# Four recurrent and attention layers in one pipeline: where the LSTM's input pair is split in its slot

## The chip, the cores and the metric

The kernel runs on one core of a Trainium2 chip. The time is that of the device for one launch, in microseconds (us). Before the change, the median of 3 runs is 761.23 us (760.56 to 763.19). The engines are called by their short names in the profile: PE is TensorE (matmuls), PEld its weight loads, DVE is VectorE, ACT is ScalarE, POOL is GpSimd, and SP is the engine that only issues transfers here.

## The reference

The input x has 64 sequences of 64 steps with 256 features, and there is one condition vector per sequence. Four layers follow each other, each added to its input:

```
x = x + rnn0(x)        # h = tanh(h @ Wh + x_t @ Wx + b), 64 steps, h starts from the condition
x = x + attention(x)   # 16 heads; each step looks at itself, its two neighbours and the condition
x = x + lstm(x)        # a = x_t @ Wx + b + h @ Wh ; i, f, o = sigmoid, g = tanh
                       # c = f * c + i * g ; h = o * tanh(c)
x = x + rnn3(x)        # as rnn0, with its own weights
```

Everything is float32. Where the products with an input don't hang on a recurrence (the attention's projections and x_t @ Wx of the LSTM), the kernel splits each operand into a rounded part (hi) and the rest (lo) and adds three fast products, hi·hi + hi·lo + lo·hi.

## The kernel before

All four layers run at once, as a pipeline over 80 slots. In slot s the first RNN does step s, and each later stage works on an older step: the keys on s-2, the scores on s-4, the mixing on s-6, the turned attention output on s-7, the output projection from s-10 on, the LSTM's input projection (GATE_X) on s-12, the LSTM's recurrence (LSTM) on s-14, and the last RNN (RNN3) on s-16. The first stages run out of steps from slot 64 on, so the last slots hold less and less work: keys end with slot 65, scores with 67, mixing with 69, the turned output with 70.

Each engine has one instruction stream, written out by hand in a loop over the slots, and engines meet at semaphores. An instruction that waits holds up everything behind it on its engine. The order of the calls in the source is thus the order of the work.

Work of stages that take two steps at a time (a pair, 128 columns) is done in every second slot. The LSTM's input is such a stage: in even slots, `split_x2(i)` on ScalarE rounds the pair's input, `x2_hi = X` (L389), and `split_x2(i)` on VectorE takes the rest, `x2_lo = X - x2_hi` (L624). TensorE's `project_gates` (L829 to L831, six matmuls of 128x512) reads both, in this slot and in the next. Its result goes through the bank `ps_k`, which the keys use too: ScalarE first copies out the keys (L446), then writes the gate bias into it (`seed_gate_x`, L398), and after the matmuls copies the result out (`keep_gate_x`, L407, twice). Then `seed_gates` (L384) puts it into the LSTM's bank for the next slot, and `keep_h2` (L436) hands the new h to TensorE.

The input pair comes from `add_attention` (L698) on VectorE, once for four steps, at the end of slots 11, 15, 19 and so on. Both pairs of these four steps hang on it: the first is split in the slot right after (12, 16, ..., 72), the second two slots later (14, 18, ..., 74). ScalarE's wait is `act.wait_ge(x2_done, i // 2 + 1)`.

The LSTM step of a slot is a chain over three engines. TensorE's `lstm_step` (L808), ScalarE's `lstm_gates` (L427), VectorE's `lstm_cell` (L596, L598, L602), ScalarE's `lstm_tanh_c` (L431), VectorE's `lstm_hidden` (L607), TensorE's `turn_lstm` (L815), ScalarE's `keep_h2` (L436). On ScalarE the keys (L446) and the seed of `ps_k` (L398) stand behind L431. When the keys are copied out, SP issues a transfer that moves them between partitions (L232), and VectorE's `products` (L668) of the same slot waits for it to land.

VectorE's attention work stands between these: `normalise` (L629 to L637), `weigh` (L647), `products` (L668), `sum_products` (L675), then `split_att` (L691) and `add_lstm` (L704). GpSimd mixes the heads (L308 to L318) and adds the first and the last layer (L326, L332).

Of the kernel before, what the change touches and what calls it, by code (L numbers as in the profile page):

```python
# [30 lines left out]
GATE_X = 12  # L31
# [6 lines left out]
def sequence_stack_kernel(nc, x_in, cond_in, cond2_in, gate_bias_in, rnn_bias_in, rnn_half_bias_in, q_bias_in, k_bias_in, v_bias_in, out_bias_in,  # L38
# [5 lines left out]
    with ctx:  # L44
# [120 lines left out]
        def wait(eng, semaphore, value):  # L165
            if value > 0:
                eng.wait_ge(semaphore, value)

        def step_of(slot, offset):
            t = slot - offset  # L170
            return t if 0 <= t < T else None
# [5 lines left out]
        def pair_columns(i):  # L177
            return columns(2 * i, 2)
# [10 lines left out]
        def alone(slot):  # L189


            which = [l for l, _ in layers(slot)]
            return which[0] if len(which) == 1 else None
# [9 lines left out]
        def width(slot):  # L203
            return D if alone(slot) is None else P
# [147 lines left out]
        def _(act):  # L352
            def rnn_tanh_step(slot):
                if slot == 0:
                    act.wait_ge(zeroed, 1)
                act.wait_ge(rnn_mm, slot + 1)
                w = width(slot)
                nc.scalar.activation(rows[:, 0:w], ps_rnn[:, 0:w], ACT.Tanh).then_inc(rnn_tanh, 1)  # L358

            def seed_rnn(slot):  # L360

                if slot == 0:
                    act.wait_ge(primed, 1)
                    act.wait_ge(ld_half_bias, 16)
                if slot == RNN3:
                    act.wait_ge(ld_bias, 16)
                wait(act, rnn_tanh, slot)
                l = alone(slot)
                b = rnn_bias[:] if l is None else rnn_half_bias[:, l]
                nc.scalar.activation(ps_rnn[:, 0:width(slot)], b, ACT.Copy).then_inc(rnn_seeded, 1)  # L370

            def seed_queries(u):
                if u == 0:
                    act.wait_ge(primed, 2)
                    act.wait_ge(ld_q_bias, 16)
                wait(act, prod_done, u)
                nc.scalar.activation(ps_q[:], q_bias[:, u % 2], ACT.Copy).then_inc(q_seeded, 1)
# [8 lines left out]
            def split_x2(i):  # L386
                act.wait_ge(x2_done, i // 2 + 1)
                wait(act, gate_x_mm, 2 * i)
                nc.scalar.activation(x2_hi[:], X[:, :, pair_columns(i)], ACT.Copy).then_inc(x2_hi_done, 1)  # L389
# [31 lines left out]
            def exponentials(i):  # L421
                act.wait_ge(shifted, i + 1)
                nc.scalar.activation(weight[:], weight[:], ACT.Exp, scale=float(HEAD_DIM) ** -0.5).then_inc(exp_done, 1)
# [83 lines left out]
            for slot in range(SLOTS):  # L507
                rnn_tanh_step(slot)
                if slot + 1 < SLOTS:
                    seed_rnn(slot + 1)  # L510
                u = step_of(slot, SCORES)
                if u is not None:
                    seed_queries(u)
                u = step_of(slot, MIX)
                if u is not None and u % 2 == 0:
                    exponentials(u // 2)
                t = step_of(slot, LSTM)
                if t is not None:
                    lstm_gates(t)
                v = step_of(slot, GATE_X)  # L520
                if v is not None and v % 2 == 0:
                    split_x2(v // 2)
                keep_hidden(slot)
                if slot == 0:
                    split_w(wk_hi[:], stage_k, ld_wk, wk_hi_done)
                if t is not None:
                    lstm_tanh_c(t)
                u = step_of(slot, KEYS)
                if u is not None:
                    keep_keys(u)  # L530
                v = step_of(slot, GATE_X)
                if v is not None and u is not None:
                    seed_gate_x(v)
                i = pair_ended(slot)
                if i is not None:
                    split_xd(i)
                u = step_of(slot, TURN)
                if u is not None:
                    split_att(u)
                if v is not None:  # L540
                    keep_gate_x(v)
                v = step_of(slot, LSTM - 1)
                if v is not None:
                    seed_gates(v)
                if t is not None:
                    keep_h2(t)
                v = step_of(slot + 1, GATE_X)
                if v is not None and step_of(slot + 1, KEYS) is None:
                    seed_gate_x(v)
                i = pair_ended(slot)  # L550
                if i is not None:
                    split_q(i)
                if slot == 1:
                    split_w(wq_hi[:], stage_q, ld_wq, wq_hi_done)
                if slot == 3:
                    act.wait_ge(ak_done, 2)
                    pad(0, slice(0, N))
                if slot == 4:
                    for k in range(KT):
                        split_w(wo_by_k(wo_hi)[:, k], stage_o[k], ld_wo, wo_hi_done, KT)  # L560
                if slot == 5:
                    for h, ps in enumerate((ps_att, ps_o)):
                        keep_relay_turned(h, ps)
                if slot == 6:
                    keep_relay_out()
                    double_wx()
                if slot == 10:
                    double_wh()
                    double_gate_bias()
                if slot == T + 1:  # L570
                    act.wait_ge(mix_done, T - RING + 2)
                    pad(PAIRS, slice(N, 2 * N))

        @block.vector
        def _(dve):
# [45 lines left out]
            def split_x2(i):  # L621
                dve.wait_ge(x2_hi_done, i + 1)
                wait(dve, gate_x_mm, 2 * i)
                nc.vector.tensor_tensor(x2_lo[:], X[:, :, pair_columns(i)], x2_hi[:].bitcast(f32),  # L624
                                        ALU.subtract).then_inc(x2_lo_done, 1)
# [81 lines left out]
            nc.vector.memset(score[:], 0.0)  # L707
            nc.vector.memset(cell[:], 0.0).then_inc(zeroed, 1)
            for slot in range(SLOTS):
                t = step_of(slot, LSTM)  # L710
                if t is not None:
                    lstm_cell(t)
                u = step_of(slot, 0)
                if u is not None:
                    add_rnn0(u)
                if slot == 0:
                    split_w(wk_lo[:], stage_k, wk_hi[:], wk_hi_done, wk_lo_done)
                if t is not None:
                    lstm_hidden(t)
                v = step_of(slot, GATE_X)  # L720
                if v is not None and v % 2 == 0:
                    split_x2(v // 2)
                u = step_of(slot, MIX)
                if u is not None:
                    if u % 2 == 0:
                        normalise(u // 2)
                    weigh(u)
                i = pair_ended(slot)
                if i is not None:
                    split_xd(i)  # L730
                u = step_of(slot, SCORES)
                if u is not None:
                    products(u)
                    sum_products(u)
                    if u % 2 == 1:
                        shift_scores(u // 2)
                u = step_of(slot, TURN)
                if u is not None:
                    split_att(u)
                if t is not None:  # L740
                    add_lstm(t)
                if slot == 6:
                    split_w(wx_lo[:].rearrange("p k h g -> p k (h g)"), stage_x,
                            wx_hi[:].rearrange("p k h g -> p k (h g)"), wx_hi_done, wx_lo_done)
                if slot == 1:
                    split_w(wq_lo[:], stage_q, wq_hi[:], wq_hi_done, wq_lo_done)
                if slot == 3:
                    set_relay_keys()
                if slot == 4:
                    dve.wait_ge(wo_hi_done, KT)  # L750
                    for k in range(KT):
                        split_w(wo_by_k(wo_lo)[:, k], stage_o[k], wo_by_k(wo_hi)[:, k], wo_hi_done, wo_lo_done)
                    set_relay_values()
                c, last = divmod(slot - OUT - 1, CHUNK)
                if last == 0 and 0 <= c < CHUNKS:
                    add_attention(c)
# [250 lines left out]
```

## Time and profile before

| | |
|---|---|
| median of 3 runs | 761.23 us (760.56 to 763.19) |
| the profiled execution, its own time | 758.01 us |
| its span, first to last instruction | 756.1 us |
| PE busy | 694.9 us, 92% |
| DVE busy | 589.1 us, 78% |
| ACT busy | 448.9 us, 59% |
| POOL busy | 420.1 us, 56% |
| mean granted clock of TensorE | 0.983 of full speed |

Busy is the time in which an engine had an instruction of the program in work. Matmuls overlap in the pipeline of TensorE, so a busy PE is not one at its peak. "idle before" in a row is the time that the engine stood still right before that instruction, and what follows the arrow is what ended it. A row's duration on VectorE or ScalarE is a little longer than the distance to the next start, since the next instruction starts before the last has drained: such distances are taken from one start to the next.

### The profile page before, as it was taken

How to read it: one execution, taken by the hardware profiler on the slowest of the kernel's cores; microseconds unless marked ns; L12 is line 12 of the kernel's file. 1: busy time of each engine (PE TensorE's matmuls, PEld its weight loads, DVE VectorE, ACT ScalarE, POOL GpSimd, SP SyncE). 2: the span in 40 equal slices, each digit the busy share in tenths (PEclk: the TensorE clock that was granted, in tenths of full speed). 3: DMA queues.
4: the chain of work that ended last, by engine and by line, in shares of the span. 5: the costliest groups of instructions: out<-in, count | busy, mean ns of one | idle time of the engine just before them, and what ended most of it. 6: DMA issues, size and time to landing. Idle time of an engine off the chain costs nothing.

```text
span 756.1 us, 12927 instructions
## 1 busy us (share of the span) xinstructions
PE 694.9 (92%) x4222; PEld 477.0 (63%) x4222; DVE 589.1 (78%) x965; ACT 448.9 (59%) x1025; POOL 420.1 (56%) x452
## 2 busy tenths in 40 slices
PE   4797889999999999999999999999999999887875
PEld 2565667666676767576666767676766667564532
DVE  1389998888889798888888897988888888884221
ACT  3435456666667575766666675757666666655453
POOL 0018876566657566656666565766556665554001
PEclk9899999999999999999999999999999999999999
DMA  8533111001112021211111120212111111000000
GB/s 326 187 87 118 36 36 29 22 22 43 43 29 57 15 55 30 55 29 36 36 43 43 31 55 16 56 29 56 29 36 37 42 29 43 15 15 2 14 1 29
DMA packets 21474, 36.10 MB, mean 48 GB/s; under 512 B 3488, under 2 KB 11296, under 8 KB 20768
## 3 DMA queue, kind: packets, MB, share of 16 engines
q1 hardware_dynamic: 21408, 35.27, 17.1%
q8 instruction: 35, 0.57, 0.3%
q14 instruction: 31, 0.25, 0.1%
HBM read 14.29 MB, written 4.19 MB: 24 GB/s over the span
## 4 chain that ended last, share of the span: by engine, by line
PE 68%; DVE 11%; ACT 10%; issue 7%; DMA 3%; POOL 1%; SPq 0%; DVEq 0%; ACTq 0%; POOLq 0%
PE ps_lstm L808 14%; PE ps_k L829 7%; PE ps_k L831 7%; PE ps_k L830 6%; PE ps_rnn L779 4%; PE ps_o L829 4%; PE ps_o L830 4%; PE ps_o L831 4%; PE ps_rnn L786 3%; PE ps_q L829 3%; PE ps_q L830 3%; PE ps_q L831 3%; ACT gate_x L407 3%; PE ps_att L871 2%; PE ps_hid L797 2%
## 5 line engine op out<-in xcount | busy, mean ns | idle before, releaser
L308 POOL TENSOR_TENSOR att<-relay_weight,relay_d 128x512 f32<-128x512 f32 x64 | 68.3, 1066 | 115.9 <-DVE relay_weight L635 108.4
L808 PE MATMUL ps_lstm<-lstm_wh,h 128*64 128x512 f32 x512 | 122.4, 599 | 10.0 <-ACT h L436 7.7
L668 DVE TENSOR_TENSOR weighing<-ps_q,key 128x1536 f32<-128x1536 f32 (+1 forms) x84 | 113.4, 1370 | 8.2 <-DMA key<-key 4.3
L313 POOL TENSOR_TENSOR weighing<-weighing 128x512 f32<-128x512 f32 x64 | 86.0, 1344 | 58.0 <-DVE weighing L647 58.0
L647 DVE TENSOR_TENSOR weighing<-ps_w,key 128x1536 f32<-128x1536 f32 (+1 forms) x84 | 113.4, 1369 | 1.1
L675 DVE TENSOR_REDUCE score<-weighing 128x24 f32<-128x1536 f32 x64 | 112.2, 1753 | 2.2
L407 ACT ACTIVATE gate_x<-ps_k 64x512 f32<-64x512 f32 x128 | 75.9, 593 | 63.7 <-PE ps_k L831 62.9
L318 POOL TENSOR_TENSOR att<-weighing 128x512 f32<-128x512 f32 x64 | 83.8, 1309 | 9.5 <-POOL weighing L315 0.4
L315 POOL TENSOR_TENSOR weighing<-weighing,att 128x512 f32<-128x512 f32 x64 | 82.2, 1285 | 0.0
L358 ACT ACTIVATE rows<-ps_rnn 128x256 f32<-128x256 f32 (+1 forms) x80 | 27.1, 339 | 88.1 <-PE ps_rnn L786 87.6
L596 DVE SCALAR_TENSOR_TENSOR gates<-gates,cell 128x128 f32<-128x128 f32 x64 | 20.9, 326 | 73.3 <-ACT gates L427 73.2
L779 PE MATMUL ps_rnn<-rnn_w,X 128*64 128x256 f32 (+1 forms) x640 | 75.4, 358 | 0.4 <-ACT ps_rnn L370 0.4
L829 PE MATMUL ps_o<-att_hi,wo_hi 128*128 128x256 f32 x256 | 74.4, 290 | 0.0
L808 PEld LDWEIGHTS ps_lstm<-lstm_wh,h 128*64 128x64 f32 x512 | 33.7, 136 | 63.0 <-issue 37.7
L292 POOL TENSOR_TENSOR xd<-X,cond 128x256 f32<-128x256 f32 x32 | 23.6, 739 | 87.6 <-DVE X L613 87.6
L830 PE MATMUL ps_o<-att_lo,wo_hi 128*128 128x256 f32 x256 | 71.7, 280 | 0.0
L831 PE MATMUL ps_o<-att_hi,wo_lo 128*128 128x256 f32 x256 | 71.5, 279 | 0.0
L786 PE MATMUL ps_rnn<-rnn_w,hid 128*64 128x256 f32 (+1 forms) x640 | 71.1, 345 | 0.0
L829 PE MATMUL ps_k<-wx_hi,x_hi 128*128 128x512 f32 x128 | 56.9, 444 | 12.5 <-DVE x_lo L624 9.2
L332 POOL TENSOR_TENSOR X<-X,hid 128x128 f32<-128x128 f32 x64 | 31.4, 490 | 55.4 <-ACT hid L418 55.4
L797 PEld LDWEIGHTS ps_hid<-identity,rows 128*128 128x128 f32 x128 | 14.2, 141 | 70.2 <-issue 52.0
L829 PE MATMUL ps_k<-wk_hi,xd_hi 128*128 128x512 f32 x128 | 56.2, 439 | 0.0
(110 smaller groups left out, 1666.7 us busy)
## 6 DMA issues: line engine op xcount, KB each, us to landing
key<-key SPq DMA_DIRECT2D x128, 128.0 KB, 2.2
out<-X SPq DMA_DIRECT2D x16, 256.0 KB, 2.5
X<-x_in SPq DMA_DIRECT2D x10, 256.0 KB, 3.0
rnn_w<-rnn_in SPq DMA_DIRECT2D x2, 512.0 KB, 5.0
key<-wk_in SPq DMA_DIRECT2D x1, 1024.0 KB, 6.0
weighing<-wq_in SPq DMA_DIRECT2D x1, 1024.0 KB, 9.1
lstm_wh<-wv_in SPq DMA_DIRECT2D x1, 1024.0 KB, 12.3
X<-x_in SPq DMA_DIRECT2D x1, 1024.0 KB, 14.3
```

The lines of the kernel that those rows point to most:

```text
L313: nc.gpsimd.tensor_tensor(mix[:, 0], mix[:, 0], mix[:, 1], ALU.add).then_inc(mix_pair, 1)
L318: nc.gpsimd.tensor_tensor(att[:, u % 2], mix[:, 0], mix[:, 2], ALU.add).then_inc(att_done, 1)
L407: last = nc.scalar.activation(gate_x[g * N:(g + 1) * N, (2 * i + s) % 3], ps_k[s * N:(s + 1) * N], ACT.Copy)
L647: last = nc.vector.tensor_tensor(by_head(mix[:, j:j + n]), w.unsqueeze(2).broadcast_to([P, n * HH, HEAD_DIM]), by_head(key[:, h, a:a + n]) ...
L668: last = nc.vector.tensor_tensor(prod[:, j:j + n], ps_q[:].unsqueeze(1).broadcast_to([P, n, HALF]), key[:, h, a:a + n], ALU.mult)
L675: nc.vector.tensor_reduce(score[:, u % 2, 0:J].rearrange("p j h -> p (j h)"), by_head(prod[:]), AX.X, ALU.add).then_inc(summed, 1)
L779: nc.tensor.matmul(ps_rnn[r, cols], X[:, k, columns(t)], rnn_w[layer][:, 0, k, w], start=False, stop=False, skip_group_check=True)
L786: last = nc.tensor.matmul(ps_rnn[r, cols], hid[:, (slot + 1) % 2, k, layer * N:(layer + 1) * N], rnn_w[layer][:, 1, k, w], start=False, st ...
L808: last = nc.tensor.matmul(ps_lstm[half * N:(half + 1) * N], h2[:, k], lstm_wh[:, k, half], start=False, stop=(k == KT - 1), skip_group_che ...
L829: nc.tensor.matmul(dst, s_hi, m_hi, start=start, stop=False, skip_group_check=True)
L830: nc.tensor.matmul(dst, s_hi, m_lo, start=False, stop=False, skip_group_check=True)
L831: return nc.tensor.matmul(dst, s_lo, m_hi, start=False, stop=stop, skip_group_check=True)
```

## The change

Both halves of the split move to the beginning of the slot's work. On ScalarE, `split_x2` now stands behind the RNN's tanh and seed and ahead of the seed of the queries, the exponentials and the LSTM's gates. On VectorE it is now the slot's first call, ahead of the LSTM's cell. Nothing else moves, and on TensorE, GpSimd and SP the streams are as before.

```
--- before.py
+++ after.py
@@ -508,6 +508,9 @@
                 rnn_tanh_step(slot)
                 if slot + 1 < SLOTS:
                     seed_rnn(slot + 1)
+                v = step_of(slot, GATE_X)
+                if v is not None and v % 2 == 0:
+                    split_x2(v // 2)
                 u = step_of(slot, SCORES)
                 if u is not None:
                     seed_queries(u)
@@ -517,9 +520,6 @@
                 t = step_of(slot, LSTM)
                 if t is not None:
                     lstm_gates(t)
-                v = step_of(slot, GATE_X)
-                if v is not None and v % 2 == 0:
-                    split_x2(v // 2)
                 keep_hidden(slot)
                 if slot == 0:
                     split_w(wk_hi[:], stage_k, ld_wk, wk_hi_done)
@@ -707,6 +707,9 @@
             nc.vector.memset(score[:], 0.0)
             nc.vector.memset(cell[:], 0.0).then_inc(zeroed, 1)
             for slot in range(SLOTS):
+                v = step_of(slot, GATE_X)
+                if v is not None and v % 2 == 0:
+                    split_x2(v // 2)
                 t = step_of(slot, LSTM)
                 if t is not None:
                     lstm_cell(t)
@@ -717,9 +720,6 @@
                     split_w(wk_lo[:], stage_k, wk_hi[:], wk_hi_done, wk_lo_done)
                 if t is not None:
                     lstm_hidden(t)
-                v = step_of(slot, GATE_X)
-                if v is not None and v % 2 == 0:
-                    split_x2(v // 2)
                 u = step_of(slot, MIX)
                 if u is not None:
                     if u % 2 == 0:
```

On ScalarE at the start of slot 44 (x_hi is the split, gates the LSTM's gates), before:

```order
L358 ACTIVATE rows<-ps_rnn 128x256
L370 ACTIVATE ps_rnn<-rnn_bias 128x256
L377 ACTIVATE ps_q<-q_bias 128x512
L423 ACTIVATE weight<-weight 128x64
L427 ACTIVATE gates<-ps_lstm 128x512
L389 ACTIVATE x_hi<-X 128x256
```

and now:

```order
L358 ACTIVATE rows<-ps_rnn 128x256
L370 ACTIVATE ps_rnn<-rnn_bias 128x256
L389 ACTIVATE x_hi<-X 128x256
L377 ACTIVATE ps_q<-q_bias 128x512
L423 ACTIVATE weight<-weight 128x64
L427 ACTIVATE gates<-ps_lstm 128x512
```

The split moved ahead of three instructions, ps_q (seed of the queries), weight (exponentials) and gates.

On VectorE at the start of slot 42, with the end of slot 41 ahead of it (X<-X,h ends slot 41, and cell is what ScalarE's tanh waits for), before:

```order
L704 TENSOR_TENSOR X<-X,h 128x2x64
L596 SCALAR_TENSOR_TENSOR gates<-gates,cell 128x128
L598 SCALAR_TENSOR_TENSOR gates<-gates 128x128
L602 SCALAR_TENSOR_TENSOR cell<-gates 128x128
L613 TENSOR_TENSOR X<-X,hid 128x2x64
L607 SCALAR_TENSOR_TENSOR gates<-gates 128x128
L624 TENSOR_TENSOR x_lo<-X,x_hi 128x256
L629 TENSOR_REDUCE total<-weight 128x16
```

and now:

```order
L704 TENSOR_TENSOR X<-X,h 128x2x64
L624 TENSOR_TENSOR x_lo<-X,x_hi 128x256
L596 SCALAR_TENSOR_TENSOR gates<-gates,cell 128x128
L598 SCALAR_TENSOR_TENSOR gates<-gates 128x128
L602 SCALAR_TENSOR_TENSOR cell<-gates 128x128
L613 TENSOR_TENSOR X<-X,hid 128x2x64
L607 SCALAR_TENSOR_TENSOR gates<-gates 128x128
L629 TENSOR_REDUCE total<-weight 128x16
```

The split moved from behind the slot's five LSTM and RNN instructions to ahead of them, right behind the last one of slot 41.

On ScalarE in slot 72, one of the last slots, where queries and exponentials have ended, before:

```order
L358 ACTIVATE rows<-ps_rnn 128x128
L370 ACTIVATE ps_rnn<-rnn_half_bias 128x128
L427 ACTIVATE gates<-ps_lstm 128x512
L389 ACTIVATE x_hi<-X 128x256
L418 ACTIVATE hid<-ps_hid 128x2x64
```

and now:

```order
L358 ACTIVATE rows<-ps_rnn 128x128
L370 ACTIVATE ps_rnn<-rnn_half_bias 128x128
L389 ACTIVATE x_hi<-X 128x256
L427 ACTIVATE gates<-ps_lstm 128x512
L418 ACTIVATE hid<-ps_hid 128x2x64
```

Here the split moved past the gates alone.

## Rows read from the trace of the kernel before

**Rows 1.** The page: the first matmul group that reads the split input.
```profile
L829 PE MATMUL ps_k<-wx_hi,x_hi 128*128 128x512 f32 x128 | 56.9, 444 | 12.5 <-DVE x_lo L624 9.2
```

**Rows 2.** Waits of PE, by window: 150 to 640 us, then 660 to 756 us.
```profile
PE ps_lstm L808 <- ACT h L436: 2.8, 12, 0.2
...
PE ps_k L829 <- DVE x_lo L624: 8.7, 4, 2.6
```

**Rows 3.** Timeline of slot 44: start us, us, engine, line, instruction, idle before.
```profile
426.36 0.68 DVE L698 TENSOR_TENSOR X<-ps_o,X 128x512 f32<-128x512 f32 x1
...
426.74 0.58 ACT L377 ACTIVATE ps_q<-q_bias 128x512 f32<-128x512 f32 x1
...
427.72 0.60 ACT L427 ACTIVATE gates<-ps_lstm 128x512 f32<-128x512 f32 x1 [0.22 <-PE ps_lstm L808]
...
428.21 0.41 ACT L389 ACTIVATE x_hi<-X 128x256 fp32r<-128x256 f32 x1
...
428.52 0.38 ACT L418 ACTIVATE hid<-ps_hid 128x256 f32<-128x256 f32 x1
...
429.82 0.42 DVE L624 TENSOR_TENSOR x_lo<-X,x_hi 128x256 fp32r<-128x256 f32 x1
...
430.16 0.27 DVE L629 TENSOR_REDUCE total<-weight 128x16 f32<-128x64 f32 x1
...
430.11 0.60 ACT L398 ACTIVATE ps_k<-gate_bias 128x512 f32<-128x512 f32 x1
...
431.02 0.48 PE L829 MATMUL ps_k<-wx_hi,x_hi 128*128 128x512 f32 x1
```

**Rows 4.** Timeline of slot 42.
```profile
404.98 0.66 DVE L704 TENSOR_TENSOR X<-X,h 128x128 f32<-128x128 f32 x1
...
405.56 0.28 DVE L596 SCALAR_TENSOR_TENSOR gates<-gates,cell 128x128 f32<-128x128 f32 x1
...
407.29 0.46 SPq L232 DMA_DIRECT2D key<-key  x1
...
407.30 0.60 ACT L398 ACTIVATE ps_k<-gate_bias 128x512 f32<-128x512 f32 x1
...
408.05 0.47 PE L829 MATMUL ps_k<-wx_hi,x_hi 128*128 128x512 f32 x1
...
409.95 1.75 DVE L668 TENSOR_TENSOR weighing<-ps_q,key 128x1536 f32<-128x1536 f32 x1
```

**Rows 5.** Timeline of slots 41 and 45: VectorE beside GpSimd.
```profile
395.84 0.53 POOL L332 TENSOR_TENSOR X<-X,hid 128x128 f32<-128x128 f32 x1
...
395.97 0.55 DVE L598 SCALAR_TENSOR_TENSOR gates<-gates 128x128 f32<-128x128 f32 x1
...
437.35 0.55 DVE L596 SCALAR_TENSOR_TENSOR gates<-gates,cell 128x128 f32<-128x128 f32 x1
```

**Rows 6.** Timeline of slots 12 and 64, ScalarE and VectorE.
```profile
99.87 0.42 ACT L389 ACTIVATE x_hi<-X 128x256 fp32r<-128x256 f32 x1 [0.94 <-DVE X L698]
...
634.15 0.68 DVE L698 TENSOR_TENSOR X<-ps_o,X 128x512 f32<-128x512 f32 x1
...
634.60 0.60 ACT L427 ACTIVATE gates<-ps_lstm 128x512 f32<-128x512 f32 x1 [0.43 <-PE ps_lstm L808]
```

**Rows 7.** Timeline of slots 70 to 75: first tanh of slots 72 to 75, TensorE waits.
```profile
691.23 0.66 PE L871 MATMUL ps_att<-identity,att 128*128 128x128 f32 x4 [1.19 <-POOL att L318]
...
708.95 0.28 ACT L358 ACTIVATE rows<-ps_rnn 128x128 f32<-128x128 f32 x1 [1.94 <-PE ps_rnn L786]
...
713.47 0.50 PE L829 MATMUL ps_k<-wx_hi,x_hi 128*128 128x512 f32 x1 [2.59 <-DVE x_lo L624]
...
718.33 0.27 ACT L358 ACTIVATE rows<-ps_rnn 128x128 f32<-128x128 f32 x1
...
724.46 0.27 ACT L358 ACTIVATE rows<-ps_rnn 128x128 f32<-128x128 f32 x1
...
732.98 0.27 ACT L358 ACTIVATE rows<-ps_rnn 128x128 f32<-128x128 f32 x1
```

More of the change, by code:

```diff
@@ L510, in _ @@
                     seed_rnn(slot + 1)
+                v = step_of(slot, GATE_X)
+                if v is not None and v % 2 == 0:
+                    split_x2(v // 2)
                 u = step_of(slot, SCORES)
@@ L519, in _ @@
                     lstm_gates(t)
-                v = step_of(slot, GATE_X)
-                if v is not None and v % 2 == 0:
-                    split_x2(v // 2)
                 keep_hidden(slot)
@@ L709, in _ @@
             for slot in range(SLOTS):
+                v = step_of(slot, GATE_X)
+                if v is not None and v % 2 == 0:
+                    split_x2(v // 2)
                 t = step_of(slot, LSTM)
@@ L719, in _ @@
                     lstm_hidden(t)
-                v = step_of(slot, GATE_X)
-                if v is not None and v % 2 == 0:
-                    split_x2(v // 2)
                 u = step_of(slot, MIX)
```

## Prediction, made before the changed kernel was run

> **What bounds the kernel now.** I read the page first, then the waits of PE by window, then the timeline of two slots in the middle, 42 and 44, and of the last ten. The page shows the promise of the change: the matmuls that read the split input sat idle for 12.5 us before their first one, 9.2 of them ended by x_lo [rows 1]. The waits by window show where that is. Behind 660 us, PE waited 8.7 us for x_lo, in 4 slots. From 150 to 640 us it never did, and its own waits sum to about 3 us in 490 [rows 2]. So there are two regimes: a long middle with all stages alive, and a tail in which keys and queries have ended and the split is late.
>
> The middle has a period of four slots, since new input comes to the LSTM once in four. I call a slot by its number modulo 4: type 0 gets new input and splits (44), type 1 doesn't split (45), type 2 splits older input (42), type 3 doesn't (43). Through types 3 and 0 PE works without a wait. But from the gates of type 0 to the seed of ps_k in type 2 the chain runs over VectorE. In slot 42, L704 began at 404.98 and lasted 0.66, and L596 followed without idle at 405.56, so the cell waited for VectorE, not for the gates. ps_k was seeded at 407.30 and the matmul that needs it began 0.75 later, at 408.05 [rows 4]. In slot 44 the same distance is 0.91 (430.11 to 431.02) [rows 3], so there PE came last and the seed had 0.91 - 0.75 = 0.16 to spare.
>
> **Type 2 in the middle.** On ScalarE the moved x_hi costs nothing here: it falls ahead of the exponentials, which wait for VectorE anyway. On VectorE x_lo now stands between L704 and L596, on the chain. An x_lo takes 0.34 from its start to the next (429.82 to 430.16) [rows 3]. Behind the cell it hid, now the cell, its tanh, the keys, the seed and the matmuls of ps_k come 0.34 later. PE then runs on without a gap, so nothing absorbs it: 12 slots (18, 22, ..., 62) x 0.34 = 4.1 us.
>
> **Type 0 in the middle.** L698 ends at 426.36 + 0.68 = 427.04, and x_hi waits for it. ScalarE is then past the start of the queries' seed (426.74). So x_hi at 427.08, 0.31 to its successor (428.21 to 428.52), then seed and exponentials, which took 427.72 - 0.22 - 426.74 = 0.76, less the 0.08 by which a start overlaps the end ahead: gates at 428.07 instead of 427.72, 0.35 later [rows 3]. On VectorE x_lo falls into the wait for the gates and costs nothing; behind L607 it is gone, so L629 comes at +0.35 - 0.34 = +0.01. The 0.35 is handed back there. It isn't on ScalarE: the seed comes 0.35 later with 0.16 to spare, so the matmuls slip by about 0.17, and with them the LSTM of type 1.
>
> Whether that reaches type 1's cell depends on GpSimd. In slot 41 L598 lasted 0.55 instead of 0.28, and ended 0.15 after GpSimd's L332 (395.84 + 0.53 = 396.37; 395.97 + 0.55 = 396.52). In slot 45 it was L596 that was held, for 0.55 [rows 5]. Where L598 was held, a later L596 is held itself and the cell comes 0.2 later. Where L596 was, the end stays. Of the type 1 slots behind those 12, seven are of the first kind (25, 29, 37, 41, 49, 53, 61): 7 x 0.2 = 1.4 us. By no holding at all it would be 12 x 0.17 = 2.0. The Trainium skill (SBUF — State Buffer, section Who interferes with whom) says that a VectorE instruction with two SBUF inputs and a GpSimd one that reads SBUF block each other fully, whoever comes second. The trace agrees with it in these rows, and I take 1.4.
>
> **A wait that could appear.** VectorE's L668 waits in the same slot for the transfer of the keys. In slot 42 it was issued at 407.29 and takes 2.2 to land by the page, so it was there by 409.5, against L668 at 409.95 [rows 4]. The keys now come 0.34 later and land at 409.85. What stands ahead of L668 on VectorE doesn't come later (+0.0). It should just hold, or cost up to 0.1 in type 0, where the LSTM's step of type 1 decides next anyway. I take 0. Queued behind L668 are the sum of the products and the whole of the next slot's VectorE work.
>
> **The beginning.** In slot 12 x_hi waited for L698 until 99.87 [rows 6]. Now the seed of the queries, 0.58, and the query matmuls wait behind it, which puts PE about 0.75 later there; VectorE comes 0.36 later, and PE had slack to it in slots 13 and 14. I take +0.4; the bounds are 0 and 0.75.
>
> **Slots 64 to 71.** Slot 64 is a type 0 slot in which PE is quicker, since the RNN works half width. L698 ends at 634.83. So x_hi at 634.86, then 0.31 and 0.68: gates at 635.85 instead of 634.60 [rows 6], +1.2. In 66 x_lo is no longer last and 0.4 comes back. In 68 x_lo is early too, but gates and cell wait for L698 as in 64, and GpSimd's chain, on which PE waits in slot 69 and 70 for the attention output (691.23) [rows 7], comes about 1.1 later. Nothing comes of 68. In 70 the matmuls can start 0.36 after L871, as elsewhere, instead of 1.63 to 1.9 later. Sum: +1.2 - 0.4 - 1.9 - 0.2 (a stretch on the lower clock that gets shorter) = -1.3. This is the least certain term: without the GpSimd chain it would be near -3, and with that chain in full near +0.5.
>
> **Slots 72 and 74.** Here ScalarE and VectorE are idle ahead of the gates, so both halves of the split are free, and PE, which waited 2.59 us for x_lo (713.47), has its input as soon as it is free. Such a slot should last as long as an odd one, 73: 724.46 - 718.33 = 6.13. It lasted 718.33 - 708.95 = 9.38 and 732.98 - 724.46 = 8.52 [rows 7]. So 3.25 + 2.4 = 5.65 us come back.
>
> **The sum.** 0.4 + 4.1 + 1.4 - 1.3 - 5.65 = -1.05 us. The profiled execution took 758.01 (span 756.1), so 757.0 for one like it. The median of the runs shown is 3.2 above that execution; the difference is taken from the median: 761.23 - 1.0 = 760.2.
>
> **The rivals.**
> 1. The middle hides it (faster). If the 0.34 in type 2 and the 0.17 in type 0 are absorbed, only beginning and tail are left: 0.4 - 1.3 - 5.65 = -6.5, 754.7 us. For it: the page's 9.2 us on x_lo is the one large wait, and VectorE is busy only 78%. Against: in slot 42 VectorE had no idle ahead of the cell, and the seed's distance of 0.75 says that PE waited for it.
> 2. The keys' transfer holds VectorE (slower). If the transfer lands some 0.2 later than reckoned, or needs 0.18 from landing to start, L668 of type 0 waits for it and the 0.35 isn't handed back. Price: up to 0.34 in each of 12 periods, +4.1, together +3.1: 764.3 us. It decides once the wait exceeds what the gates of type 1 leave VectorE (0 to 0.26). For it: the slack in slot 42 is 0.45 at most, and 0.34 of it goes. Against: it takes all of the slack and more in every period.
> 3. The tail gives less, since in slots 64 to 70 the gates wait for L698 and GpSimd's chain carries it on: -1.3 becomes +0.5, sum +0.8: 762.0 us. That is inside no change.
>
> **How the numbers follow.** A measurement of this kernel can tell about 0.3% (2.3 us) from no change. My forecast, with the third rival as its upper side, has 0.57; its own range is 758.0 to 762.5. Rival 1, in full or by half (757.7 and below), has 0.24, rival 2 0.15, and 0.04 is left for what I don't see. The range to hold 8 in 10 is 757.0 to 763.5. Some of the forecast's own spread falls beyond 2.3 us on the fast side, and some of the rivals' halves inside: faster 0.26, same 0.57, slower 0.17.
>
> **What would show it.** In the profile after, PE's wait for x_lo is gone. The middle, from the tanh of slot 20 to that of slot 60, 415.4 us before, is 4 to 6 us longer; rival 1 says that it's the same, rival 2 says 8 or more, with waits of L668 in type 0 slots on the keys' transfer. In type 2, L596 starts 0.34 behind x_lo, with no idle. Slots 72 and 74 last about 6.1 us each. Slot 64 is 1.2 longer. I'd be wrong at once if PE had its own reason to start at 408.05 in slot 42, or if L698 in type 0 came early enough for x_hi.

## The result, and the profile after

The changed kernel took 756.46 us (median of 5 runs, 755.44 to 756.67), against 761.23 us (760.56 to 763.19). The ratio is 0.9931, 95% interval 0.9905 to 0.9957: faster by 0.69%, or some 5 us. I had forecast 760.2 within 757.0 to 763.5, no change. The result fell just below the range, and its interval leaves out 1.00.

The profiled execution took 756.53 us, its span is 754.7. From the page of the changed kernel, the group that answers to [rows 1] is the second line (columns: busy us, mean ns of one, idle before it and what ended most of that):

```profile
span 754.7 us, 12927 instructions
...
L829 PE MATMUL ps_k<-wx_hi,x_hi 128*128 128x512 f32 x128 | 55.8, 436 | 6.8 <-ACT ps_k L398 5.7
```

The matmuls' idle time went from 12.5 us, 9.2 of them ended by x_lo, to 6.8, and what ends most of it now is ScalarE's seed of ps_k (L398). The waits of TensorE in the changed kernel, first from 150 to 640 us, then, from the second line on, from 660 to 756, answer to [rows 2]:

```profile
PE ps_k L829 <- ACT ps_k L398: 4.2, 12, 0.5
...
PE ps_hid L815 <- DVE gates L607: 8.0, 8, 2.1
...
PE ps_att L871 <- POOL att L318: 2.7, 2, 2.5
...
PE ps_k L829 <- DVE x_lo L624: 1.1, 1, 1.1
```

So a wait for x_lo of 8.7 us in four slots shrank to 1.1 in one, and in the middle a wait of 4.2 us for the seed is new, in 12 slots, with 0.35 each. These are the 12 slots of type 2 that the prediction charged with 0.34.

The timeline gives the time from slot to slot, from the start of the RNN's tanh (the first thing ScalarE does in a slot; that of slots 72 to 75 is shown in [rows 7]) to the same in a later slot. Each column is one profiled execution, in us:

| slots | before | before_again | after | after_again |
|---|---|---|---|---|
| start to 12 | 96.8 | 98.0 | 98.4 | 96.9 |
| 12 to 16 | 38.1 | 38.3 | 38.8 | 38.4 |
| 16 to 64 | 498.0 | 498.1 | 501.7 | 501.4 |
| 64 to 72 | 76.1 | 76.3 | 73.2 | 73.1 |
| 72 to 76 | 29.6 | 29.5 | 23.5 | 23.5 |
| 76 to the end | 17.5 | 18.7 | 19.0 | 21.3 |

The first and the last stretch don't hold the change and vary by up to 2 and 4 us from one execution to the next. The four between repeat within 0.4. Their differences sum to +0.4 + 3.5 - 3.0 - 6.0 = -5.1 us (means of two), beside 4.8 by the medians. The last stretch was 2 us longer in the two executions of the changed kernel, at a granted clock of 0.73 to 0.93 in slots 76 and 77, where the kernel before had 0.98 to 1.00. Kernels with an unchanged tail had that too in some profiles (0.80 in slot 77 of type0_only below), so whether the change moves a part of the low clock there is open.

### The profile page after: what moved, and what is told of

It is laid out like the page before. It is cut to its first block, busy times and chain, and to the rows that moved or that the text cites. A ratio compares the mean times of both kernels' runs of the same rounds, so it can differ in the third digit from the quotient of the medians.

```text
span 754.7 us, 12927 instructions
## 1 busy us (share of the span) xinstructions
PE 695.3 (92%) x4222; PEld 476.7 (63%) x4222; DVE 594.0 (79%) x965; ACT 446.9 (59%) x1025; POOL 419.1 (56%) x452
## 4 chain that ended last, share of the span: by engine, by line
PE 49%; DVE 20%; ACT 12%; issue 9%; DMA 6%; POOL 2%; SPq 0%; DVEq 0%; ACTq 0%; POOLq 0%
PE ps_lstm L808 10%; DMA key<-key 6%; DVE weighing L668 5%; PE ps_k L829 5%; PE ps_k L831 4%; DVE score L675 4%; PE ps_k L830 4%; PE ps_rnn L779 4%; PE ps_o L829 3%; PE ps_o L830 3%; PE ps_o L831 3%; PE ps_rnn L786 3%; ACT key L446 3%; ACT gates L427 2%; ACT gate_x L407 2%
## 5 line engine op out<-in xcount | busy, mean ns | idle before, releaser
L668 DVE TENSOR_TENSOR weighing<-ps_q,key 128x1536 f32<-128x1536 f32 (+1 forms) x84 | 113.7, 1373 | 10.4 <-DMA key<-key 6.2
L647 DVE TENSOR_TENSOR weighing<-ps_w,key 128x1536 f32<-128x1536 f32 (+1 forms) x84 | 113.4, 1369 | 1.1
L808 PEld LDWEIGHTS ps_lstm<-lstm_wh,h 128*64 128x64 f32 x512 | 34.0, 137 | 63.4 <-issue 38.1
L596 DVE SCALAR_TENSOR_TENSOR gates<-gates,cell 128x128 f32<-128x128 f32 x64 | 21.5, 336 | 64.0 <-ACT gates L427 63.4
L830 PE MATMUL ps_o<-att_lo,wo_hi 128*128 128x256 f32 x256 | 71.5, 279 | 0.0
L831 PE MATMUL ps_o<-att_hi,wo_lo 128*128 128x256 f32 x256 | 71.4, 279 | 0.0
L332 POOL TENSOR_TENSOR X<-X,hid 128x128 f32<-128x128 f32 x64 | 31.4, 490 | 47.4 <-ACT hid L418 47.4
L829 PE MATMUL ps_q<-wq_hi,q_hi 128*128 128x512 f32 x128 | 51.9, 405 | 5.9 <-ACT ps_q L377 5.8
```

Source lines behind the costliest of these rows:

```text
L647: last = nc.vector.tensor_tensor(by_head(mix[:, j:j + n]), w.unsqueeze(2).broadcast_to([P, n * HH, HEAD_DIM]), by_head(key[:, h, a:a + n]) ...
L668: last = nc.vector.tensor_tensor(prod[:, j:j + n], ps_q[:].unsqueeze(1).broadcast_to([P, n, HALF]), key[:, h, a:a + n], ALU.mult)
L808: last = nc.tensor.matmul(ps_lstm[half * N:(half + 1) * N], h2[:, k], lstm_wh[:, k, half], start=False, stop=(k == KT - 1), skip_group_che ...
L829: nc.tensor.matmul(dst, s_hi, m_hi, start=start, stop=False, skip_group_check=True)
L830: nc.tensor.matmul(dst, s_hi, m_lo, start=False, stop=False, skip_group_check=True)
L831: return nc.tensor.matmul(dst, s_lo, m_hi, start=False, stop=stop, skip_group_check=True)
```

## The experiments

Each has an edit of the kernel before unless said otherwise. The slot tables of all follow the last of them.

**The same kernels again.** No edit.

> The kernel before, unchanged. The profiled execution of it took 758.01 us, its timed runs 760.6 to 763.2. Theory (clock): the 3.2 us between them are granted clock in the last slots; then new profiled executions show medians of about 761 with a mean clock below 0.983 and longer slots behind slot 64. Rival (loads): they are in the first slots, where the input weights arrive; then slot 12 begins later than 96.75 us and the slots behind it last as before. The ratio is 1.00 either way.

Measured: 760.28 us (12 runs, 756.6 to 765.4), beside 761.61 for the other runs of it on that chip; ratio 0.9987 (0.9965 to 1.0009). Neither theory for the 3.2 us between the first profiled execution and its timed runs was right alone: of the 2.7 us by which this span is longer, 1.3 come before slot 12 and 1.2 behind slot 76. Slots 64 to 76 take as long as in the first profile, though the low clock fell on other slots: 68 ran at full clock (0.81 before), 70 at 0.75 (0.86), 72 at full clock (0.82) and 74 at 0.81 (1.00). Over these 12 runs time goes with the mean granted clock of TensorE: 756.6 us at 0.990, 765.4 at 0.971, with a correlation of -0.91. The single profiled execution that my sum went by was one on the quick side.

> The changed kernel, unchanged. Both theories: ratio 0.993, about 756.5 us. In the trace the tanh of slot 16 to that of slot 64 takes 501.7 us again (498.0 before the change), and the first RNN slot 12 begins at 96 to 99 us, depending on the loads.

Measured: 756.78 us (755.84 to 758.65), ratio 0.9935 (0.9913 to 0.9957). As expected.

**Early in the tail alone, and in the middle alone.**

This is an edit of the changed kernel, shortened (each engine has its own `early`, with the same slots here):

```
# tail_only: early where slot >= 66;  mid_only: early where slot < 66
 v = step_of(slot, GATE_X)
-if v is not None and v % 2 == 0:
+if v is not None and v % 2 == 0 and early(slot):
     split_x2(v // 2)
```

(and at the old place with `not early(slot)`, on both engines.)

> The split stands early only in slots 66 to 74, and where it was before in slots 12 to 64. My theory: the early split costs 3.7 us in slots 16 to 64, 0.7 in 12 to 15 and 1.1 in 64 and 65, and gives 9 to 10 back in the rest; so this kernel is faster than the changed one by 4 to 5.5 us: about 751.5. Rival (the middle is free, the traces differ by chance): as the changed kernel, 756.5 within 1.

Measured: 752.80 us (751.62 to 753.78), ratio 0.9876 (0.9854 to 0.9898).

> The split stands early in slots 12 to 64, and where it was before in slots 66 to 74. My theory: slower than before by 0.7 + 3.7 + 1.1 = 5.5 us, about 766.5. Rival (the middle is free): 761 within 1.

Measured: 767.10 us (764.08 to 768.55), ratio 1.0059 (1.0035 to 1.0082). The two signs are shown: by the medians the change loses 5.5 us in slots 12 to 65 (4.5 by the ratio) and gains 8.8 in the rest, and my rival 1, a free middle, has fallen. The two don't add up to the 4.8 of the whole change exactly: the intervals of the two ratios reach about 1.8 us to either side.

**Which slots of the middle.**

```
# type0_only: early where slot % 4 == 0 and slot < 66
# type2_only: early where slot % 4 == 2 and slot < 66
```

> Early split only in the slots with new input, 12, 16, ..., 64; elsewhere as before. My theory: gates and keys of these slots come 0.35 later, VectorE gets it back by L629, and what reaches the next period is 0.05 to 0.15 each, since GpSimd holds the cell of the next slot and L668 waits for the keys by less than 0.1. So 12 periods give about +1, slots 12 and 64 give +1.5, and the whole is 2 to 3 us slower than before: 763.5 to 764.5. Rival (the transfer of the keys holds VectorE in these slots): the 0.35 stays in every period, +4 and +1.5: 766.5 or more.

Measured: 762.95 us (760.51 to 765.49), ratio 1.0027 (1.0003 to 1.0051). The window of type0_only from the tanh of slot 16 to that of slot 64 (columns: its length, then busy us of PE, PEld, DVE, ACT, POOL, granted clock, DMA share, GB/s):

```profile
135.62:633.58 497.96, 493.52 (x2930) 337.98 (x2928) 430.62 (x715) 321.06 (x721) 311.26 (x335) 1.00 0.15 38
```

497.96 us, against 498.01 in the kernel before. In the middle, the early split of type 0 costs nothing in sum. Its loss is in slots 12 to 15 (38.7) and in 64 and 65 (21.3 instead of 20.1).

> Early split only in the slots that split older input, 14, 18, ..., 62; elsewhere as before. My theory: the place of one x_lo on VectorE, 0.34 each, 12 times: +4 us, 765 to 766. Rival (TensorE had its own reason to start then, and the middle's loss comes from the other slots): +1 at most.

Measured: 764.50 us (760.27 to 767.5), ratio 1.0059 (1.0032 to 1.0085). Slots 16 to 64 take 501.9 us, +3.9 for 12 slots: 0.33 each. The whole loss of the middle is one x_lo on VectorE, ahead of the cell.

**One half alone.** ScalarE's call moved as in the change, VectorE's left where it was.

> Only ScalarE's half is early, VectorE's x_lo stands where it did. Theory: in the slots with new input the gates come 0.35 later, and without x_lo moved out of the chain behind the cell VectorE doesn't get it back, so a period takes up to 0.35 more; slots 16 to 64 take 2 to 4 us more than the 498.0 of before. The tail keeps its waits for x_lo, slot 64 costs 1.1, slot 68 1.2: 765 to 768. Rival (ScalarE's early half is covered by the matmuls): 761 to 763.

Measured: 768.71 us (767.74 to 770.22), ratio 1.0108 (1.0088 to 1.0127), a little above what was expected. Slots 16 to 64 take 501.3 us, +3.3. Here only type 0 can lose (in type 2 ScalarE's half is ahead of a wait), so the 0.35 by which the gates come late there does cost when x_lo stays behind the cell, some 0.3 in each period, and next to nothing when it moves too. That is the hand-back of the prediction's type 0 part.

**The clock by itself.**

```
+FILLED = {68: 14, 70: 12, 72: 20, 74: 20}
 ...
+if slot in FILLED:
+    pe.wait_ge(prod_done, T)
+    for _ in range(FILLED[slot]):
+        nc.tensor.matmul(ps_q[:, 0:P], identity[:], identity[:], start=True, stop=True,
+                         is_transpose=True, skip_group_check=True)
 if v is not None:
     project_gates(v)
```

> The kernel before, with transposes of the identity into an unused bank on TensorE, 14, 12, 20 and 20 of them, ahead of the wait for x_lo in slots 68, 70, 72 and 74. They do no work for the output. Theory (clock): in slots 68, 70 and 72 TensorE ran its six ps_k matmuls in 2.2, 2.65 and 2.2 us instead of 1.46, since the granted clock was 0.66, 0.52 and 0.64 there, after it had stood idle for x_lo. With the fill it stays at 1.00, and the kernel is 2 to 3 us faster than before, 758 to 759, though x_lo comes as late as before. Rival (the low clock has another cause, or those matmuls were not on the path): 761 within 1.

Measured: 757.40 us (754.52 to 758.90), beside 760.27 for the kernel before (28 runs, 754.9 to 765.5); ratio 0.9966 (0.9940 to 0.9991). Useless work on TensorE made the kernel 2.9 us faster. Here are slots 64 to 71 of three kernels, the kernel before, the one with the fill, and the changed kernel, and then slots 72 to 75 of the same three (below the header of that view: PEclk is the granted clock):

```profile
core 0: us, PE busy (x) PEld busy (x) DVE busy (x) ACT busy (x) POOL busy (x), PEclk, DMA share, GB/s
632.88:708.95 76.07, 64.81 (x418) 44.40 (x416) 51.42 (x89) 43.10 (x103) 37.10 (x42) 0.96 0.07 18
632.87:706.51 73.64, 64.61 (x444) 44.95 (x442) 50.91 (x90) 43.12 (x103) 37.19 (x42) 1.00 0.07 19
638.98:712.13 73.15, 61.89 (x418) 42.02 (x416) 53.68 (x89) 42.68 (x103) 37.22 (x42) 1.00 0.07 19
708.95:738.59 29.64, 21.18 (x128) 11.47 (x124) 6.45 (x21) 16.27 (x41) 2.11 (x4) 0.94 0.03 9
706.51:735.42 28.91, 23.99 (x168) 14.58 (x164) 6.47 (x21) 16.28 (x42) 2.12 (x4) 1.00 0.03 10
712.13:735.66 23.53, 19.55 (x128) 10.15 (x124) 6.34 (x21) 16.13 (x42) 2.41 (x4) 1.00 0.04 12
```

Slots 64 to 71 take 76.07 us before and 73.64 with the fill, slots 72 to 75 take 29.64 and 28.91: the low clock costs 2.4 and 0.7 us there. The changed kernel runs all twelve slots at 1.00, so beside the fill it shows what the place of the split is worth at full clock: 0.5 us in slots 64 to 71 and 5.4 in 72 to 75.

Now the stretch from close by. First slot 70 of the kernel before, from its first ps_k matmul to the turning of the new h, in the columns of the view above:

```profile
693.51:696.16 2.65, 2.65 (x6) 1.97 (x7) 0.55 (x1) 0.00 (x0) 0.00 (x0) 0.52 0.04 9
```

Then the same piece in the changed kernel, where the turn also waits 0.29 for the hidden state:

```profile
697.74:699.68 1.94, 1.65 (x10) 1.03 (x7) 1.40 (x4) 0.70 (x3) 1.53 (x4) 1.00 0.00 0
```

And slot 70 with the fill, its timeline and a window over its ps_k matmuls (line numbers of that kernel: L949 is the fill, L830 the first ps_k matmul, L816 the turn; ahead of them the slot's tanh and the turned attention output, L872, which is L871 in the kernel before):

```profile
687.10 0.27 ACT L359 ACTIVATE rows<-ps_rnn 128x128 f32<-128x128 f32 x1
...
690.30 0.66 PE L872 MATMUL ps_att<-identity,att 128*128 128x128 f32 x4 [1.36 <-POOL att L319]
...
690.79 1.47 PE L949 MATMUL ps_q<-identity 128*128 128x128 f32 x12
...
692.60 0.50 PE L830 MATMUL ps_k<-wx_hi,x_hi 128*128 128x512 f32 x1 [0.33 <-DVE x_lo L625]
...
694.10 0.27 PE L816 MATMUL ps_hid<-identity,gates 128*128 128x128 f32 x1
...
692.50:694.80 2.30, 2.20 (x12) 1.89 (x13) 0.64 (x2) 0.50 (x1) 0.00 (x0) 1.00 0.01 4
```

Before, TensorE had stood for x_lo and then ran at a granted clock of 0.52 (about its 1.2 GHz level), 2.65 us for the piece. In the changed kernel, and with the fill, it is 1.00 (2.4 GHz), and with the fill the piece lasts 694.10 - 692.60 = 1.50 us, although x_lo comes no earlier. The fill changes nothing but what TensorE does while it waits, so it shows that the low clock of slot 70 hangs on the idle stretch ahead, and the timed runs show that it is on the path. An idle stretch doesn't always bring it: slot 70 was low in the profiles of both executions of the kernel before, but slot 68 in the first alone, and after the same wait of 2.6 us slot 72 was low in the first and 74 in the second. What decides between them is open.

**A place between the two.** In every even slot that isn't early, VectorE's x_lo goes in front of the LSTM's hidden state, where VectorE waits for ScalarE's tanh; ScalarE's half stays at its old place. VectorE's part of the edit, shortened (in the slots that are early, both calls stand as in the changed kernel):

```
+v = step_of(slot, GATE_X)
+if v is not None and v % 2 == 0 and not early(slot):
+    split_x2(v // 2)
 if t is not None:
     lstm_hidden(t)
-v = step_of(slot, GATE_X)
-if v is not None and v % 2 == 0:
-    split_x2(v // 2)
# between_only: early nowhere
# between_tail: early where slot == 66 or slot >= 70, both engines
```

> In every even slot ScalarE splits where it did before, and VectorE's x_lo stands between the first RNN's addition and the LSTM's hidden state. Nothing is early. Theory: it takes the middle's gain of between_tail alone, 2 us in slots 16 to 64, and in slots 66 to 74 x_lo comes 0.4 to 0.6 earlier than before, five times, together 4 to 5 us faster than before: 755 to 757. Rival (the gain of between_tail over tail_only came from the tail): less than 1 us in slots 16 to 64.

Measured: 752.92 us (752.41 to 753.89), ratio 0.9897 (0.9879 to 0.9914), better than expected (between_tail, which the expectation speaks of, ran first and follows below). The timeline of VectorE in its slot 42 (L605 is the cell's first instruction, L633 x_lo, L616 the hidden state, L638 the next stage):

```profile
405.83 0.28 DVE L605 SCALAR_TENSOR_TENSOR gates<-gates,cell 128x128 f32<-128x128 f32 x1
...
406.63 0.29 DVE L622 TENSOR_TENSOR X<-X,hid 128x128 f32<-128x128 f32 x1
...
406.83 0.42 DVE L633 TENSOR_TENSOR x_lo<-X,x_hi 128x256 fp32r<-128x256 f32 x1
...
407.16 0.29 DVE L616 SCALAR_TENSOR_TENSOR gates<-gates 128x128 f32<-128x128 f32 x1
...
407.36 0.28 DVE L638 TENSOR_REDUCE total<-weight 128x16 f32<-128x64 f32 x1
```

x_lo takes 0.33 from start to start, of which the 0.18 of idle ahead of the hidden state paid more than half; L638 now starts 1.53 behind L605, where it was 407.36 - 405.56 = 1.80 before. Slots 16 to 64 take 495.8 us, 2.3 less. In slots 64 to 71 it gains 3.9 us, but not all by the place: this profile ran them at a granted clock of 1.00, and beside the kernel with the fill, which did too, the gain is 73.6 - 72.2 = 1.4. The rest, about 2.4, is the low clock that didn't come. Slots 72 to 75 gain 0.7, at a clock below full in 72 to 74 (0.83, 0.95 and 0.80).

> In slots 12 to 64 and in 68 ScalarE splits where it did before, and VectorE's x_lo stands between the first RNN's addition and the LSTM's hidden state, where VectorE waited 0.18 for the tanh. In slots 66, 70, 72 and 74 both halves are early. Theory: in the middle the new h comes 0.1 later, which nothing waits for, and VectorE gains 0.2 in each second slot: 0 to 3 us better than the early split in the tail alone (752.8), and 68 is better by 0 to 1: 750 to 752.5. Rival (the hidden state's place matters): slower than 752.8.

Measured: 747.50 us (746.02 to 749.18), ratio 0.9835 (0.9799 to 0.9871): 1.65% faster than before, and 9 us ahead of the change itself. It is the best of all that ran, 2.5 us below the range that I expected. Against tail_only, 5.3 us slower, the traces account for 3.5 (2.0 in slots 16 to 64, 1.4 in 64 to 72); the rest lies in the first and last stretch and isn't explained.

The slot tables of all these, in us, each of one profiled execution (fill_before is the kernel before with the fill):

| slots | tail_only | mid_only | type0_only | type2_only | act_only | fill_before | between_only | between_tail |
|---|---|---|---|---|---|---|---|---|
| 12 to 16 | 38.2 | 38.7 | 38.7 | 38.2 | 38.8 | 38.2 | 38.2 | 38.2 |
| 16 to 64 | 498.0 | 501.3 | 498.0 | 501.9 | 501.3 | 498.1 | 495.8 | 495.9 |
| 64 to 72 | 72.9 | 76.4 | 76.3 | 75.4 | 78.8 | 73.6 | 72.2 | 71.4 |
| 72 to 76 | 23.5 | 29.6 | 29.6 | 29.7 | 29.1 | 28.9 | 29.0 | 23.5 |

## Why the prediction was wrong, step by step

**Type 2 was right.** Slots 41 and 42 of the changed kernel, which answer to [rows 5] and [rows 4]:

```profile
399.80 0.46 POOL L332 TENSOR_TENSOR X<-X,hid 128x128 f32<-128x128 f32 x1
...
399.88 0.53 DVE L596 SCALAR_TENSOR_TENSOR gates<-gates,cell 128x128 f32<-128x128 f32 x1 [0.36 <-ACT gates L427]
...
409.05 0.65 DVE L704 TENSOR_TENSOR X<-X,h 128x128 f32<-128x128 f32 x1
...
409.63 0.41 DVE L624 TENSOR_TENSOR x_lo<-X,x_hi 128x256 fp32r<-128x256 f32 x1
...
409.96 0.28 DVE L596 SCALAR_TENSOR_TENSOR gates<-gates,cell 128x128 f32<-128x128 f32 x1
...
411.70 0.60 ACT L398 ACTIVATE ps_k<-gate_bias 128x512 f32<-128x512 f32 x1
...
412.45 0.47 PE L829 MATMUL ps_k<-wx_hi,x_hi 128*128 128x512 f32 x1 [0.45 <-ACT ps_k L398]
```

L704 runs into x_lo, x_lo into the cell 0.33 later, the seed of ps_k stands 0.75 ahead of its matmul, and TensorE has idled 0.45. 4.1 us were forecast, 3.9 are measured with type 2 alone.

**The mechanism of type 0 was right, its price was not.** Slot 44, beside [rows 3], starting with the tanh (426.00 before):

```profile
430.41 0.39 ACT L358 ACTIVATE rows<-ps_rnn 128x256 f32<-128x256 f32 x1 [2.35 <-PE ps_rnn L786]
...
430.78 0.68 DVE L698 TENSOR_TENSOR X<-ps_o,X 128x512 f32<-128x512 f32 x1
...
431.49 0.42 ACT L389 ACTIVATE x_hi<-X 128x256 fp32r<-128x256 f32 x1 [0.28 <-DVE X L698]
...
431.81 0.58 ACT L377 ACTIVATE ps_q<-q_bias 128x512 f32<-128x512 f32 x1
...
432.48 0.58 ACT L427 ACTIVATE gates<-ps_lstm 128x512 f32<-128x512 f32 x1
...
434.57 0.27 DVE L629 TENSOR_REDUCE total<-weight 128x16 f32<-128x64 f32 x1
...
434.85 0.60 ACT L398 ACTIVATE ps_k<-gate_bias 128x512 f32<-128x512 f32 x1
...
435.59 0.47 PE L829 MATMUL ps_k<-wx_hi,x_hi 128*128 128x512 f32 x1
```

Counted from the tanh, x_hi starts at 1.08 as forecast, the gates at 2.07 (1.72 before, 2.07 forecast), the seed at 4.44 (4.11 before), its matmul at 5.18 (5.02 before, +0.16 for a forecast 0.17), and L629 at 4.16, as before. What failed is the step "type 1's cell comes 0.2 later, 7 times". In slot 41 the forecast event came: L596 arrived 0.15 later and was held by GpSimd; it lasted 0.53 instead of 0.29 (399.88 + 0.53 = 400.41). But GpSimd's L332 lasted 0.46 there, not 0.53, so it let go earlier. I had kept its end fixed, though it was itself stretched by the instruction that I moved: in the two type 1 slots of the changed kernel where no VectorE instruction ran as L332 started (25 and 41) it lasted 0.45 and 0.46, in the ten others, and in all twelve before, 0.51 to 0.59. From the tanh of slot 40, the cell's L602 starts at 12.33 (400.71) instead of 12.21, +0.12. In the seven slots that I named it comes 0.01 to 0.15 later, 0.4 us in all instead of 1.4.

Besides, slot 16 of the kernel before had a stall of 0.47 between L598 and L602 that did not come back, and slot 17, where L598 was held too and which I had not listed, has its cell 0.6 earlier; why that stall was there is open. With type 0 alone the sum over the middle is 0.0, where I had 1.4. The middle as a whole: 5.5 forecast, 3.5 measured, and from slot 20 to slot 60 3.6 (419.0 instead of 415.4), where I had named 4 to 6 as the sign.

The held instruction of slot 41 ended 0.15 behind GpSimd's, both before and after, which is less than the 0.28 that it takes alone. So these rows show that the two hold each other, but not that the one is blocked in full.

**The wait of rival 2 came and decided nothing.** In slot 44 L668 starts 1.74 behind L647 instead of 1.68, 0.06 late, held by the transfer of the keys. It was forecast at up to 0.1. That the transfer holds it shows in the distance from its issue (L232) to L668: in the even slots of the middle 2.65 us or more before, and 2.34 to 2.48 in the changed kernel, which is what the odd slots mostly have in both. So type 2 had about 0.3 to spare, not 0.45, and is held there too, without a loss beyond the 0.33 of its x_lo. Type 1's gates come later than that anyway.

**The beginning was right:** +0.4 forecast, +0.4 measured.

**Slots 64 to 71: nearly right in the waits, wrong in the clock.** Slot 64 (it begins at 638.98), beside [rows 6]:

```profile
640.94 0.42 ACT L389 ACTIVATE x_hi<-X 128x256 fp32r<-128x256 f32 x1 [1.36 <-DVE X L698]
...
641.93 0.58 ACT L427 ACTIVATE gates<-ps_lstm 128x512 f32<-128x512 f32 x1
```

x_hi waits 1.36 for L698, and the gates start 2.95 behind the tanh instead of 1.72: +1.23 for 1.2. What the stretch holds, slot by slot, in us from tanh to tanh:

| slots | before | before_again | fill_before | after |
|---|---|---|---|---|
| 64 and 65 | 20.15 | 20.16 | 20.14 | 21.27 |
| 66 and 67 | 18.54 | 18.52 | 18.53 | 18.15 |
| 68 and 69 | 16.63 | 15.57 | 15.56 | 16.85 |
| 70 and 71 | 20.75 | 22.01 | 19.41 | 16.88 |

Slots 64 and 65 take 1.1 more and 66 0.4 less, as forecast. For the rest the fair partner is the kernel with the fill, at full clock like the changed one. Against it slots 68 and 69 take 1.3 more, since TensorE waits 2.5 us for GpSimd's attention output in 69; 1.1 of that comes back in 70, where the same output is there sooner (L871 stands 2.07 behind the tanh instead of 3.20). That leaves 0.2 of what I called nothing. Slots 69 and 70 of the changed kernel (slot 70 begins at 695.25):

```profile
690.62 0.66 PE L871 MATMUL ps_att<-identity,att 128*128 128x128 f32 x4 [2.46 <-POOL att L318]
...
695.25 0.27 ACT L358 ACTIVATE rows<-ps_rnn 128x128 f32<-128x128 f32 x1
...
697.32 0.65 PE L871 MATMUL ps_att<-identity,att 128*128 128x128 f32 x4 [0.24 <-POOL att L318]
...
697.74 0.48 PE L829 MATMUL ps_k<-wx_hi,x_hi 128*128 128x512 f32 x1
...
699.68 0.33 PE L815 MATMUL ps_hid<-identity,gates 128*128 128x128 f32 x1 [0.29 <-DVE gates L607]
```

In slot 70 the six matmuls start 0.42 behind L871's start instead of 2.30 (2.28 in the kernel before): 1.9, as forecast. But the turn behind them has a wait of its own, for the LSTM's hidden state, so from the first of them to the turn it takes 1.94 instead of 1.50, and 1.4 is left of the 1.9. At full clock the sum is then +1.1 - 0.4 + 0.2 - 1.4 = -0.5, where my terms without the clock make -1.1.

The term that was badly mis-sized is the last, "-0.2, a stretch on the lower clock that gets shorter". It measured -2.4 in the kernel before and -2.6 in before_again: in the kernel before 1.1 in slots 68 and 69, and in slot 70 1.15 in the six matmuls (2.65 instead of 1.50) and 0.4 in the output matmuls behind them. I had the row of the wait and not the one of the clock beside it, though the page showed a mean of 0.983 and a middle at 1.00, so that all of the missing clock lay at the ends. The stretch: -1.3 forecast, -3.0 measured.

**Slots 72 and 74 were right.** The first ps_k matmul and the turn in slot 72:

```profile
713.81 0.48 PE L829 MATMUL ps_k<-wx_hi,x_hi 128*128 128x512 f32 x1
...
716.16 0.33 PE L815 MATMUL ps_hid<-identity,gates 128*128 128x128 f32 x1 [0.70 <-DVE gates L607]
```

No wait is left ahead of the matmul, the turn waits for the hidden state as in odd slots, and slots 72 to 75 take 5.9, 6.1, 5.9 and 5.6 us. -5.65 forecast, -6.0 measured, of which 0.6 is clock by the kernel with the fill.

**The reference of the sum.** The forecast went by differences to the median, which holds. But the two profiled executions differ by only 1.5 us (758.01 and 756.53), near my -1.05, and that would have been luck: the changed one began 1.7 us later at slot 12. With the stretches that hold the change, the miss is 4 us: 2.0 in the middle, 1.7 in slots 64 to 71, 0.4 behind.

**The time lies where rival 1 put it, and for another reason.** "In full or by half (757.7 and below)" takes in 756.46. But type 2's 0.34 wasn't absorbed, it came in all 12 periods; only type 0's part was. The other half of the miss is the clock, which no rival had.

## What to carry to other kernels

Split a placement by the regime that it meets: the same instruction, moved to the front of its slot, cost 0.33 us where the chain ran over its engine and gave about 3 us, clock included, where the engine idled, and the best kernel keeps one place for each. Before moving an instruction to an engine's front, look for an idle gap behind the chain's last instruction there; x_lo in a gap of 0.18 us, one place earlier, made the middle 2.3 us shorter. When an idle stretch of TensorE goes, price the granted clock of the matmuls behind it too, and when an instruction that another engine holds is moved, the holder's own end moves as well.

## What the runs showed of the hardware

- The same six matmuls of 128x512 took 2.65 us at a granted clock of 0.52 and 1.50 at 1.00, and 12 transposes of the identity, run while TensorE waited, were enough to keep it at 1.00 in slot 70. The four such fills, of 12 to 20, were worth 2.9 us in the whole kernel.
- Between runs of one kernel, 756.6 us at a mean clock of 0.990 and 765.4 at 0.971: the mean clock of a run tells most of its spread here (correlation -0.91 over 12 runs).
- An addition on GpSimd (L332, in the slots of type 1 before and after) lasted 0.45 and 0.46 us in the two slots where VectorE was idle at its start and 0.51 to 0.59 with a two-input VectorE instruction at work, and the VectorE instruction that started beside it ended 0.15 behind it (0.14 to 0.16): the holding goes both ways, so neither end can be kept fixed.
